# A Mamba scan stage in which the product with C moves from VectorE to TensorE and ScalarE, and B is spread by DMA

## What was changed

The spread rows in PSUM go. B is stored to DRAM once and read back for each state as a broadcast to 128 partitions, into a ring of three buffers. C is turned once so that time lies on the partitions. Each `h` is turned by TensorE in tiles of 128 by 128, ScalarE scales it on its way out of PSUM with the column of C, and the matmul that sums over the states has the scaled tile as its weights and the identity as its moving operand, which turns it back. `u` times D becomes a matmul with a diagonal matrix, and ScalarE copies `y` out. `h` is double buffered. The two batches form one run of 32 groups `g`. The convolution input `xp` is freed before the scan.

```diff
-def mamba_scan_stage(nc, ident, bc, delta, du, a_neg, u, d_param, y):
+def mamba_scan_stage(nc, ident, bc, b_dram, delta, du, a_neg, u, d_param, y):
+    G = BATCH * STATE
+    PAIRS = QT // 2
     with Stage(nc, "mscan") as s:
-        pb, pc, py = s.ps("pb", [P, SEQ]), s.ps("pc", [P, SEQ]), s.ps("py", [P, DH, SEQ])
-        da, dbu = s.sb("da", [P, 4, SEQ]), s.sb("dbu", [P, 2, DH, SEQ])
-        h, hc = s.sb("h", [P, DH, SEQ]), s.sb("hc", [P, 4, SEQ])
-        b_ready, c_ready, b_used, hc_done = s.sem("b_ready"), s.sem("c_ready"), s.sem("b_used"), s.sem("hc_done")
-        da_done, y_sum, y_used, scan_done = s.sem("da_done"), s.sem("y_sum"), s.sem("y_used"), s.sem("scan_done")
-        waited = s.sem("waited")
-        NK = STATE * DH
-        HALVES = SEQ // CH
-        CREDIT = DH
+        ht, ct, py = s.ps("ht", [P, 2, 2, DH, P]), s.ps("ct", [P, NT, 32]), s.ps("py", [P, DH, SEQ])
+        da, dbu, h = s.sb("da", [P, 4, SEQ]), s.sb("dbu", [P, 2, DH, SEQ]), s.sb("h", [P, 2, DH, SEQ])
+        bb, hc, c_t = s.sb("bb", [P, 3, SEQ]), s.sb("hc", [P, 4, 2, DH, P]), s.sb("c_t", [P, NT, 32])
+        stored, c_turned, c_ready = s.sem("stored"), s.sem("c_turned"), s.sem("c_ready")
+        b_in = [s.sem(f"b_in{i}") for i in range(3)]
+        b_used, da_done, scan_done = s.sem("b_used"), s.sem("da_done"), s.sem("scan_done")
+        diag_d, d_made = s.sb("diag_d", [P, DH, P]), s.sem("d_made")
+        turned, hc_done, summed, y_taken = s.sem("turned"), s.sem("hc_done"), s.sem("summed"), s.sem("y_taken")
         block = s.block()
         @block.sync
         def _(sp):
-            sp.sem_inc(b_used, CREDIT)
-            sp.sem_inc(hc_done, 4)
-            sp.sem_inc(y_used, DH)
-            sp.sem_inc(scan_done, 4)
-            sp.sem_inc(y_sum, 4)
+            sp.dma_start(b_dram, bc[0:STATE, :]).then_inc(stored, 16)
+            sp.wait_ge(stored, 16)
+            for g in range(G):
+                b, n = divmod(g, STATE)
+                if g >= 3:
+                    sp.wait_ge(b_used, (g - 2) * DH)
+                sp.dma_start(bb[:, g % 3, :], b_dram[n, b * SEQ:(b + 1) * SEQ].partition_broadcast(P)
+                             ).then_inc(b_in[g % 3], 16)
         @block.tensor
         def _(pe):
-            for b in range(BATCH):
-                def spread_b(n):
-                    pe.wait_ge(b_used, b * NK + n * DH + CREDIT)
-                    for j in range(HALVES):
-                        last = nc.tensor.matmul(pb[:, ch(j)], ident[:, n:n + 1].to_broadcast([P, P]),
-                                                bc[:, bass.ds(b * SEQ + j * CH, CH)], start=True, stop=True)
-                    last.then_inc(b_ready, 1)
-                def spread_c(n):
-                    pe.wait_ge(hc_done, b * NK + n * DH + 4)
-                    for j in range(HALVES):
-                        last = nc.tensor.matmul(pc[:, ch(j)], ident[:, STATE + n:STATE + n + 1].to_broadcast([P, P]),
-                                                bc[:, bass.ds(b * SEQ + j * CH, CH)], start=True, stop=True)
-                    last.then_inc(c_ready, 1)
-                def add_up(n):
+            for t in range(NT):
+                last = nc.tensor.transpose(ct[:, t, :], bc[0:32, t * P:(t + 1) * P], ident[0:32, 0:32])
+            last.then_inc(c_turned, 1)
+            def turn(q):
+                g, p = divmod(q, PAIRS)
+                if p == 0:
+                    pe.wait_ge(scan_done, (g + 1) * DH)
+                if q >= 2:
+                    pe.wait_ge(hc_done, q - 1)
+                for i in range(2):
                     for f in range(DH):
-                        k = n * DH + f
-                        pe.wait_ge(hc_done, b * NK + k + 1 + 4)
-                        if n == 0:
-                            pe.wait_ge(y_used, b * DH + f + 1)
-                        for j in range(HALVES):
-                            last = nc.tensor.matmul(py[:, f, ch(j)], ident, hc[:, k % 4, ch(j)],
-                                                    start=n == 0, stop=n == STATE - 1)
-                        last.then_inc(y_sum, 1)
-                spread_b(0)
-                for n in range(STATE + 1):
-                    if n + 1 < STATE:
-                        spread_b(n + 1)
-                    if n < STATE:
-                        spread_c(n)
-                    if n:
-                        add_up(n - 1)
+                        t = 2 * p + i
+                        last = nc.tensor.transpose(ht[:, q % 2, i, f, :], h[:, g % 2, f, t * P:(t + 1) * P], ident)
+                last.then_inc(turned, 1)
+            def skip_term(b):
+                pe.wait_ge(d_made, DH)
+                if b:
+                    pe.wait_ge(y_taken, b * DH)
+                for f in range(DH):
+                    for c in range(SEQ // CH):
+                        nc.tensor.matmul(py[:, f, ch(c)], diag_d[:, f, :], u[f][:, b * SEQ + c * CH:b * SEQ + (c + 1) * CH],
+                                         start=True, stop=False)
+            def add_up(q):
+                g, p = divmod(q, PAIRS)
+                b, n = divmod(g, STATE)
+                if n == 0 and p == 0:
+                    skip_term(b)
+                pe.wait_ge(hc_done, q + 1)
+                for i in range(2):
+                    for f in range(DH):
+                        t = 2 * p + i
+                        last = nc.tensor.matmul(py[:, f, t * P:(t + 1) * P], hc[:, q % 4, i, f, :], ident,
+                                                start=False, stop=n == STATE - 1 and (t + 1) % (CH // P) == 0)
+                last.then_inc(summed, 1)
+            LAG = 2
+            for q in range(G * PAIRS + LAG):
+                if q < G * PAIRS:
+                    turn(q)
+                if q >= LAG:
+                    add_up(q - LAG)
         @block.scalar
         def _(act):
-            for b in range(BATCH):
-                for n in range(STATE):
-                    for f in range(DH):
-                        k = n * DH + f
-                        act.wait_ge(scan_done, b * NK + k + 1)
-                        act.sem_inc(waited, 1)
-                        nc.scalar.activation(da[:, k % 4, :], delta[f][:, bass.ds(b * SEQ, SEQ)], ACT.Exp,
-                                             scale=a_neg[:, f, n:n + 1]).then_inc(da_done, 1)
+            def decay(k):
+                g, f = divmod(k, DH)
+                b, n = divmod(g, STATE)
+                if k >= 4:
+                    act.wait_ge(scan_done, k - 3)
+                nc.scalar.activation(da[:, k % 4, :], delta[f][:, b * SEQ:(b + 1) * SEQ], ACT.Exp,
+                                     scale=a_neg[:, f, n:n + 1]).then_inc(da_done, 1)
+            def weigh(q):
+                g, p = divmod(q, PAIRS)
+                b, n = divmod(g, STATE)
+                act.wait_ge(turned, q + 1)
+                if q >= 4:
+                    act.wait_ge(summed, q - 3)
+                for i in range(2):
+                    ins = nc.scalar.activation(hc[:, q % 4, i, :, :], ht[:, q % 2, i, :, :], ACT.Copy,
+                                               scale=c_t[:, b * QT + 2 * p + i, STATE + n:STATE + n + 1])
+                ins.then_inc(hc_done, 1)
+            def output(b):
+                act.wait_ge(summed, (b + 1) * STATE * PAIRS)
+                for f in range(DH):
+                    nc.scalar.activation(y[f][:, b * SEQ:(b + 1) * SEQ], py[:, f, :], ACT.Copy).then_inc(y_taken, 1)
+            for k in range(4):
+                decay(k)
+            act.wait_ge(c_turned, 1)
+            nc.scalar.activation(c_t[:, :, :], ct[:, :, :], ACT.Copy).then_inc(c_ready, 1)
+            act.wait_ge(c_ready, 1)
+            for g in range(G):
+                for p in range(PAIRS):
+                    if p < DH and g + 2 < G:
+                        decay((g + 2) * DH + p)
+                    if p == DH and g % STATE == 0 and g:
+                        output(g // STATE - 1)
+                    weigh(g * PAIRS + p)
+            output(BATCH - 1)
         @block.vector
         def _(dve):
-            for b in range(BATCH):
-                def input_term(n, f):
-                    if f == 0:
-                        dve.wait_ge(b_ready, b * STATE + n + 1)
-                    nc.vector.tensor_tensor(dbu[:, n % 2, f, :], du[f][:, bass.ds(b * SEQ, SEQ)], pb[:, :],
-                                            ALU.mult).then_inc(b_used, 1)
-                def scan(n, f):
-                    k = n * DH + f
-                    dve.wait_ge(da_done, b * NK + k + 1)
-                    dve.wait_ge(b_used, b * NK + k + 1 + CREDIT)
-                    dve.wait_ge(hc_done, b * NK + k + 1 - DH + 4)
-                    nc.vector.tensor_tensor_scan(h[:, f, :], da[:, k % 4, :], dbu[:, n % 2, f, :], 0.0,
-                                                 ALU.mult, ALU.add).then_inc(scan_done, 1)
-                def output_term(n, f):
-                    k = n * DH + f
```

(59 more changed lines are left out.)

## What the kernel has to compute

```python
def step(state, inp):
    u_t, d_t, B_t, C_t = inp
    dA = jnp.exp(d_t[:, :, None] * A[None])
    dB = d_t[:, :, None] * B_t[:, None, :]
    state = dA * state + dB * u_t[:, :, None]
    y_t = jnp.einsum('bn,bdn->bd', C_t, state)
    return (state, y_t)
...
_, ys = jax.lax.scan(step, x0, seq_inputs)
y = jnp.swapaxes(ys, 0, 1)
y = y + u * D_param
```

## Baseline

| | |
|---|---|
| median of 3 runs | 1851.54 us (1847.48 to 1851.55) |
| the profiled execution's own time | 1850.6 us |
| span of the profile | 1848.8 us |
| granted TensorE clock, mean of the span | 0.891 |
| PE busy | 1447.0 us (78%) |
| DVE busy | 1165.9 us (63%) |
| ACT busy | 775.3 us (42%) |
| POOL busy | 359.6 us (19%) |
| 64 scans, L869 | 145.9 us, 2283 ns each |
| 64 products with B, L861 | 77.0 us, 1206 ns each |

### Profiler output for the unedited kernel

One profiled execution on the slowest core, in us unless ns is written; L12 is line 12 of the kernel. 1 busy time (PEld: TensorE's weight loads), 2 busy tenths in 40 slices (PEclk: granted clock), 3 DMA queues, 4 the chain that ended last, 5 costly groups with the idle time before them and its releaser, 6 DMA issues. The chain is left out here.

```text
span 1848.8 us, 34544 instructions
## 1 busy us (share of the span) xinstructions
PE 1447.0 (78%) x12425; PEld 806.9 (44%) x12521; DVE 1165.9 (63%) x2345; ACT 775.3 (42%) x1452; POOL 359.6 (19%) x827
## 2 busy tenths in 40 slices
PE   5668886568778877849999968637899996699995
PEld 3334454223333334424555535424455553355553
DVE  2523332479999986438788823374778882688882
ACT  1312221452222212325677724302477772377773
POOL 0522220100000000035223302200432230322321
PEclk7679996779999997968999979866899998899998
DMA  7011111000000000332211111102221111221111
GB/s 263 29 32 32 33 30 50 1 0 0 0 0 1 0 0 1 131 101 80 80 64 62 61 44 33 49 2 65 77 87 63 59 61 35 67 81 59 66 59 61
DMA packets 70699, 93.43 MB, mean 51 GB/s; under 512 B 12970, under 2 KB 47660, under 8 KB 69556
## 3 DMA queue, kind: packets, MB, share of 16 engines
q1 hardware_dynamic: 67012, 83.96, 13.9%
q0 software_dynamic: 3520, 7.27, 1.2%
HBM read 59.75 MB, written 34.98 MB: 51 GB/s over the span
## 5 line engine op out<-in xcount | busy, mean ns | idle before, releaser
L1306 ACT ACTIVATE att_prob<-att_scoresT 128x512 f32<-128x512 f32 x864 | 474.2, 596 | 222.0 <-PE att_scoresT L1249 208.5
L1340 DVE CUSTOM_DVE_ANT_0 att_masked_row<-att_wide,mask 128x640 bf16<-128x640 f32 (+3 forms) x384 | 392.7, 1023 | 89.6 <-PE att_wide L1232 88.9
L1249 PE MATMUL att_scoresT<-a_qs,a_ks 128*128 128x128 bf16 (+2 forms) x1728 | 292.5, 263 | 18.6 <-DMA a_qs<-att_rows_m 10.9
L1264 PE MATMUL att_out<-att_prob,att_vh 128*9 128x128 f32 x6912 | 225.7, 274 | 2.9 <-ACT att_prob L1306 2.9
L1340 DVE CUSTOM_DVE_ANT_0 att_masked_row<-att_narrow,mask 128x128 bf16<-128x128 f32 (+3 forms) x384 | 187.2, 487 | 61.0 <-PE att_narrow L1232 60.9
L1232 PE MATMUL att_wide<-a_ks,a_qs 125*128 125x512 bf16 (+3 forms) x768 | 208.3, 353 | 6.8 <-DVE att_negm L1340 1.8
L1249 PEld LDWEIGHTS att_scoresT<-a_qs,a_ks 128*128 128x128 bf16 x1824 | 135.4, 98 | 153.2 <-ACT att_prob L1306 47.9
L1264 PEld LDWEIGHTS att_out<-att_prob,att_vh 128*9 128x9 f32 x6912 | 169.9, 91 | 34.0 <-issue 20.5
L852 ACT ACTIVATE mscan_da<-m_delta,m_a_neg 128x1024 f32<-128x1024 f32 x64 | 73.2, 1148 | 203.4 <-DVE mscan_h L869 203.4
L1232 PE MATMUL att_narrow<-a_ks,a_qs 125*128 125x128 bf16 (+3 forms) x384 | 120.1, 313 | 44.7 <-DMA a_qs<-in_alibi_q 22.8
L869 DVE TENSOR_TENSOR_SCAN mscan_h<-mscan_da,mscan_dbu 128x1024 f32<-128x1024 f32 x64 | 145.9, 2283 | 0.0
(11 more groups left out here) (323 smaller groups left out, 1905.4 us busy)
## 6 DMA issues: line engine op xcount, KB each, us to landing
a_qs<-q_parts SPq DMA_DIRECT2D x96, 144.0 KB
a_ks<-k_parts SPq DMA_DIRECT2D x96, 144.0 KB
ctx<-att_ctx SPq DMA_DIRECT2D x96, 128.0 KB, 4.2
k_parts<-a_k_parts SPq DMA_DIRECT2D x20, 256.0 KB, 4.0
q_parts<-a_q_parts SPq DMA_DIRECT2D x18, 256.0 KB, 3.1
m_moe_up<-in_moe_up SPq DMA_DIRECT2D x2, 2048.0 KB, 16.3
m_moe_down<-in_moe_down SPq DMA_DIRECT2D x2, 2048.0 KB, 20.6
moe_gin<-slots SPq DMA_DIRECT2D x62, 65.0 KB, 1.9
```

The lines of the kernel that those rows point to most:

```text
L1249: last = nc.tensor.matmul(st[:, n % 2, t * P:(t + q1 - q0) * P], ks[u % BUFS][:, kt * P:(kt + 1) * P], qs[u % BUFS][:, q0 * P:q1 * P], sta ...
L1264: last = nc.tensor.matmul(out[32 * tile:32 * tile + HD + 1, half * P:(half + 1) * P], vh[:, u % BUFS, kt * (HD + 1):(kt + 1) * (HD + 1)], ...
L1306: nc.scalar.activation(prob[:, n % SLOTS, :], st[:, n % 2, :], ACT.Exp).then_inc(exp_done, 1)
L1340: nc.vector.tensor_tensor_reduce(masked_row[:, n % ROWS, 0:(qt + 1) * P], ps[:, 0:(qt + 1) * P], mask[:, SEQ - (qt + 1) * P:SEQ], -1.0, FL ...
```

## Timing with the edit

Run time went down by 3.7%.

| | before | after |
|---|---|---|
| median | 1851.47 us (1847.48 to 1851.55, 4 runs) | 1779.74 us (1776.09 to 1786.70, 4 runs) |
| ratio | | 0.9627, 95% interval 0.9591 to 0.9664 |
| the profiled execution's own time, its span | 1850.6 us, 1848.8 us | 1776.9 us, 1775.2 us |
| last write of `du` to the first read of the layer norm's means of `y` | 305.0 us | 235.6 us |

The kernel became 71.7 us faster. The two profiled spans differ by 73.6 us. Of that, 69.4 us lie in the scan stage. 5.8 us more lie ahead of it and -1.6 us behind it, in code that does the same work in both.

What follows compares the result with a forecast made beforehand. The prediction took VectorE's instructions in the scan stage as the bound. Loop -72, seam -3, start +6, end +2 and coupling +3 made -64 us together, so 1788 us, range 1776 to 1812.

Steps and rivals of the forecast that it cites:

- Only VectorE's list counts for the pace: Scan stage: VectorE, busy throughout, sets the state's time; without two multiplications with C it falls from 8.89 to 6.64 us.
- The other two engines fit below 6.64 us: Scan loop, each state: TensorE needs 5.8 us and ScalarE 5.4 us, with little to spare for handshakes.
- Loop, and the seam: Scan stage: 32 states at 6.64 not 8.89 us, -72 us; between the batches 6.6 becomes about 3.5 us, -3.
- Start: Before the first multiplication: B goes out and comes back by DMA, +6 us.
- End: After the last scan: four pairs turned, scaled, summed and y copied, about 9.5 us against 7.4 before, +2 us.
- Coupling between the engines: Scan stage: an allowance of +3 us for coupling, added beside the end's term.
- The way to slower: Scan stage: TensorE granted half its clock takes 11.6 us a state, kernel about 1947 us; chance of slower 0.03.

Runs made afterwards that it cites:

- the C part alone: The changed kernel with B spread over the partitions by TensorE again, not by DMA: 1808.76 us, ratio 0.9781 against the kernel before.
- the B part alone: The kernel before with B by DMA through DRAM and a ring of three, nothing else changed: 1853.49 us, ratio 1.0017.
- the four variants: Changed kernel with B spread by TensorE, 1808.76 us, or one h buffer, 1960.36; kernel before with B by DMA, 1853.49, also without C multiplication, 1775.33.

## Looking back

### Why the prediction was right, and which of its terms missed

The prediction was 1788 us, 64 us less than before; it came to 1779.7, 71.7 less. The main cause is the one it named: within a state VectorE was busy without a gap in both kernels, and two of its six instructions a state (the products with C, 1.12 us each) left it. The state went from 8.89 to 6.64 us. The total was also helped by terms that missed in opposite directions: loop and seam gave 3 us less than forecast, and start, end and coupling cost 8.4 us less.

- *Only VectorE's list counts for the pace.* Held. With B by DMA alone, and all six instructions left, the kernel took 1853.5 us beside 1847.9 of the kernel before, at 8.90 us a state (ratio 0.9991 to 1.0043, no change). With B by DMA and the product with C left out altogether it took 1775.3 us at 6.63 us a state, so that turning, scaling and turning back cost nothing in the loop of the changed kernel.
- *The other two engines fit below 6.64 us: TensorE 5.8 us, ScalarE 5.4.* Held, at 5.60 and 5.31 us busy in 6.70. By the starts of its instructions TensorE needs 5.3 us a state. An eviction with its factor takes ScalarE 0.43 us, not the 0.384 of the forecast. In the loop, where 4 transposes alternate with 8 product instructions, the granted clock was 1.00. The Trainium skill, TensorE: Matmul & The Clock Gate, "Part 4: PE-mode transpose", states that transposes don't count for the clock gate as other work does. No run here tests that for transposes alone; in this mixture they did not lower the clock. The margin is thin: with B spread by TensorE again (four instructions, 1.72 us more a state) TensorE was busy all the time, the state took 7.04 us and the kernel 1808.8. So the C part alone gives 39.1 us, the B part alone gives nothing, and the whole gain needs both.
- *Loop, and the seam where one batch's `y` is finished and the next batch begins: -75 us.* Measured -72.0, from the first product with B to the end of the last scan (289.7 us before, 217.6 after). The count was the error: the forecast took 32 states, and from the first state's first scan to the last state's lie 31, 31 x 2.25 = 69.8. The seam and the first states of the batches gave the other 2.3. The seam cost 6.35 us before (a wait of 3.95 us and 2.4 us of additions) and a wait of 4.4 us after, where the forecast had 6.6 and 3.5.
- *Start: +6 us, for B's way out and back by DMA.* Mis-sized: +2.2 us, as the first product with B begins 6.37 us after the last write of `du` and began 4.13 us after it. B went out in 2.5 us, and the first broadcast row of 512 KB was in use 3.6 us after its issue began at 383.9. The forecast added the DMA's time to the old start, but the old start held a wait of 4.13 us for TensorE's spreading, which falls away.
- *End: +2 us, for turning, scaling and summing the last state.* Right for what it priced: `y` is complete 9.4 us after the last scan and was complete 7.4 us after it. But the layer norm's first subtraction comes only 0.4 us later than before (11.65 and 11.22 us after the last scan): the norm's first two products took 2.05 us before, with a granted clock of 0.56 from 688.1 to 692.0, and 1.10 us after, at 1.00. That gain was in no term.
- *Coupling between the engines: +3 us.* There was next to none in the loop. VectorE's only waits on the turning were 5.0 us, 4.4 of them at the seam, which has its term, and 0.6 in the first states.
- In sum the stage gained 69.4 us, where the terms had 64. The profiled executions add 5.8 us ahead of the stage. 2.8 of them lie in the norm and input projection of layer 1, the same work, which took 34.6 us at a granted clock of 0.75 before and 31.8 us at 0.84 after; the other 3.0 lie still further ahead. Whether the change has a part in this is open: from the projection's first product to the last write of `du` the one trace of the kernel before has 61.9 us, and the traces of the changed kernel and of the four variants, which all free the convolution input early, have 59.4 to 59.7.
- *The way to slower, TensorE at half its clock.* It didn't come: TensorE's pause between two states was 1.1 us in the state read, and the granted clock was 0.96 over the first batch after the first scan and 1.00 over the second after the seam. The danger was real in a neighbour of this kernel: with one buffer for `h`, TensorE stood still 4.9 us a state, began its bursts at a granted clock of 0.50 (the lower of its two levels, 1.2 GHz), and the kernel took 1960.4 us, 12.68 us a state.

### What to carry to other kernels

Where one engine is busy without a gap, count its instructions a round, take away what another engine can do, and then add up the others at full detail: here TensorE came to 5.3 us of 6.64, and 1.7 us more made it the limit. A part that gives nothing alone (B by DMA, 1853.5 us beside 1847.9) can be what the other part needs: on top of the C part it took the stage from 253.6 to 235.6 us. So the two are to be judged together. The longer route over two more engines was free in the loop because `h` was buffered a whole state ahead; with one buffer the same instructions took 12.68 us a state and not 6.64.

### What the runs showed of the hardware

An f32 product of 128 columns with new weights each time is two instructions that TensorE takes at 0.11 us each, at full clock, and an f32 transpose of 128 by 128 one instruction of the same 0.11 us; the weight loads lay beneath them. A scan of 1024 f32 columns takes 2283 ns where a product takes 1206. The Trainium skill, DVE: opcode table, instruction layouts, handler registers and perf-mode slots, "6. Datapath and trigger behaviour", has the built-in scan at half throughput, and the trace agrees with about half (a factor of 1.9). The broadcast of B moved about 80 GB/s in the loop, and neither the scans nor the products changed their durations by it (2283 and 2290 ns, 1206 and 1205 ns). Unchanged layer norm code took 15.3 us in one execution and 19.5 in another, at granted clocks of 0.89 and 0.61: of a difference of some ten microseconds between two executions, part can come from code that is the same in both. Behind the scan stage the six profiled executions (the kernels before and after, and the four variants) took from 1156.8 to 1173.0 us for the same work, so a part of a change is better read from its own stage than from the kernel's time.
